# Sink attention: exponentials read from the scores' banks with the peak as bias, and an output projection of three rounded products

### Which function is being tuned?

```python
x = x + _L2_attn_ref(_layernorm(x, axis=-1), ...)

def _L2_attn_ref(hidden_states, Wq, bq, Wk, bk, Wv, bv, Wo, bo, sinks):
    ...
    q = _interleaved_rope(q, cos, sin) * SCALE
    k = _interleaved_rope(k, cos, sin) * SCALE
    k = jnp.repeat(k, groups, axis=2)
    v = jnp.repeat(v, groups, axis=2)
    scores = jnp.einsum('bquh,bkuh->buqk', q, k)
    ...
    sink_logits = jnp.broadcast_to(sinks[None, :, None, None], (b, H, s, 1))
    combined = jnp.concatenate([scores, sink_logits], axis=-1)
    probs = jax.nn.softmax(combined.astype(jnp.float32), axis=-1)
    attn = probs[..., :-1].astype(hidden_states.dtype)
    out = jnp.einsum('buqk,bkuh->bquh', attn, v)
    return jnp.einsum('bquh,uhm->bqm', out, Wo) + bo
```

### What does the change do?

In the sink attention, VectorE no longer subtracts the peak. It makes the peak times -0.125, and ScalarE takes the exponentials head by head, eight instructions a unit, out of the scores' two banks with that as bias; the next scores wait for the exponentials (`exp_done`). The output weights are split once, in four parts, into a high part rounded to fp32r (ScalarE) and the rest (GpSimd); each unit's attention output is split likewise by ScalarE and VectorE. The output projection is then high x high, high x low and low x high, 12 products a unit.

```diff
--- before.py
+++ after.py
@@ -2153,7 +2153,8 @@
     nc, HD = core.nc, 64
     w = core.weights("L2a")
     proj = {n: w[n].rearrange("p (k n) -> p k n", k=KD) for n in "qkv"}
-    wo = w["o"].rearrange("p (m n) -> p m n", m=16)
+    OUT = 4 * D
+    columns = lambda a: slice(a * OUT, (a + 1) * OUT)
     PIECES = [(0, "k"), (0, "q0"), (0, "q1"), (0, "v"), (0, "q2"), (0, "q3"),
               (1, "k"), (1, "q0"), (1, "v"), (1, "q1"), (1, "q2"), (1, "q3")]
     ROPES = [j for j, (_, kind) in enumerate(PIECES) if kind != "v"]
@@ -2163,17 +2164,20 @@
     UNIT_AT, TOTAL_AT, TURN_AT, OUT_AT = 3, 4, 5, 6
     STEPS = OUT_AT + NU
     SHARED = 6
+    WO_AT = [1, 3, 5, 6]
     SM = 3
     block = core.sublayer()
     block.dead = (0, 0)
     sem = lambda n: core.sem(f"L2a_{n}")
-    carve = core.work("L2a")
+    carve, exact_carve = core.work("L2a"), core.exact_work()
+    wo_high, wo_low = exact_carve(4 * OUT), exact_carve(4 * OUT)
+    oT_high, oT_low = exact_carve(2, 512), exact_carve(2, 512)
     s = norm_state(core, "L2a", carve)
     xcur = core.xnT.rearrange("p k b t -> p k (b t)")
     raw, cos_part, sin_part, turned_in = (carve(2, 512) for _ in range(4))
     qT, kT, v = carve(2, 16, P), carve(2, 4, P), carve(2, 512)
-    sm, pT, oT = carve(SM, 2, 512), carve(2, 512), carve(2, 512)
-    peak, sinks, sink_part, total = carve(2, 8), carve(32), carve(2, 8), carve(2, 8)
+    sm, pT = carve(SM, 2, 512), carve(2, 512)
+    peak, peak_neg, sinks, sink_part, total = carve(2, 8), carve(2, 8), carve(32), carve(2, 8), carve(2, 8)
     p_bank, x_bank, s_bank, t_bank, o_bank, y_bank = (
         core.bank[0], core.bank[1], core.bank[2:4], core.bank[4:6], core.bank[6], core.bank[7])
 
@@ -2187,11 +2191,13 @@
     sinks_done = sem("sinks_done")
     piece_made, piece_done, parts_done, roped = sem("piece_made"), sem("piece_done"), sem("parts_done"), sem("roped")
     rope_turned, rope_done = sem("rope_turned"), sem("rope_done")
-    scores_made, peaks, peak_done, moved = sem("scores_made"), sem("peaks"), sem("peak_done"), sem("moved")
+    scores_made, peaks, peak_done, peak_negated = sem("scores_made"), sem("peaks"), sem("peak_done"), sem("peak_negated")
+    wo_high_done, wo_low_done = sem("wo_high_done"), sem("wo_low_done")
     exp_done, summed, total_done, total_inv, p_done = (
         sem("exp_done"), sem("summed"), sem("total_done"), sem("total_inv"), sem("p_done"))
-    p_turned, pT_done, o_made, oT_done, y_made, bias_added = (
-        sem("p_turned"), sem("pT_done"), sem("o_made"), sem("oT_done"), sem("y_made"), sem("bias_added"))
+    p_turned, pT_done, o_made, y_made, y_part, bias_added = (
+        sem("p_turned"), sem("pT_done"), sem("o_made"), sem("y_made"), sem("y_part"), sem("bias_added"))
+    oT_high_done, oT_low_done = sem("oT_high_done"), sem("oT_low_done")
     last_p_done = sem("last_p_done")
     last_pT_done = sem("last_pT_done")
     n_vector, n_gpsimd, n_tensor, n_scalar = normalise(core, s)
@@ -2214,6 +2220,11 @@
                     pool.wait_ge(rope_turned, r - 1)
                 nc.gpsimd.tensor_tensor(turned_in[:, r % 2, :], cos_part[:, r % 2, :], sin_part[:, r % 2, :],
                                         ALU.add).then_inc(roped, 1)
+            if step in WO_AT:
+                a = WO_AT.index(step)
+                pool.wait_ge(wo_high_done, a + 1)
+                nc.gpsimd.tensor_tensor(exact(wo_low[:, columns(a)]), w["o"][:, columns(a)], wo_high[:, columns(a)],
+                                        ALU.subtract).then_inc(wo_low_done, 1)
             if inside(step, TOTAL_AT) and step - TOTAL_AT < NU - 1:
                 u = step - TOTAL_AT
                 pool.wait_ge(total_inv, u + 1)
@@ -2252,7 +2263,7 @@
                     keep_clock(core, 5, 7, D)
                 pe.wait_ge(rope_done, ROPES.index(PIECES.index((i, f"q{a}"))) + 1)
                 if u:
-                    pe.wait_ge(moved, u)
+                    pe.wait_ge(exp_done, u)
                 for m in range(4):
                     for e in range(2):
                         last = nc.tensor.matmul(s_bank[e][:, m * P:(m + 1) * P],
@@ -2289,7 +2300,7 @@
                 if u == NU - 1:
                     keep_clock(core, 3, 0, 0)
                 if u:
-                    pe.wait_ge(oT_done, u)
+                    pe.wait_ge(oT_low_done, u)
                 for e in range(2):
                     if e == 1 and u == NU - 1:
                         pe.wait_ge(last_pT_done, 1)
@@ -2303,12 +2314,25 @@
             if inside(step, OUT_AT):
                 u = step - OUT_AT
                 i, a = u // 4, u % 4
-                pe.wait_ge(oT_done, u + 1)
+                y = (y_bank, x_bank)[i][:, 0:D]
+                turned = lambda part, m: exact(part[:, u % 2, m * P:(m + 1) * P])
+                out_of = lambda part, m: exact(part[:, (4 * a + m) * D:(4 * a + m + 1) * D])
+                pe.wait_ge(oT_high_done, u + 1)
+                if i == 0:
+                    pe.wait_ge(wo_low_done, a + 1)
                 for m in range(4):
-                    last = nc.tensor.matmul((y_bank, x_bank)[i][:, 0:D], oT[:, u % 2, m * P:(m + 1) * P], wo[:, 4 * a + m, :],
-                                            start=(a == 0 and m == 0), stop=(a == 3 and m == 3))
-                if a == 3:
-                    last.then_inc(y_made, 1)
+                    nc.tensor.matmul(y, turned(oT_high, m), out_of(wo_high, m), start=(a == 0 and m == 0), stop=False)
+                    nc.tensor.matmul(y, turned(oT_high, m), out_of(wo_low, m), start=False, stop=False)
+                pe.wait_ge(oT_low_done, u + 1)
+                for m in range(4):
+                    last = nc.tensor.matmul(y, turned(oT_low, m), out_of(wo_high, m), start=False, stop=(a == 3 and m == 3))
+                last.then_inc(y_made if a == 3 else y_part, 1)
+
+    def units_read(eng, u):
+
+        eng.wait_ge(y_part, u + 1 - (u + 1) // 4)
+        if u % 4 == 3:
+            eng.wait_ge(y_made, (u + 1) // 4)
 
     @block.scalar
     def _(act):
@@ -2332,12 +2356,22 @@
             if inside(step, TURN_AT):
                 u = step - TURN_AT
                 act.wait_ge(o_made, u + 1)
-                nc.scalar.copy(oT[:, u % 2, :], o_bank[:, :]).then_inc(oT_done, 1)
+                if u >= 2:
+                    units_read(act, u - 2)
+                nc.scalar.activation(exact(oT_high[:, u % 2, :]), o_bank[:, :], ACT.Copy).then_inc(oT_high_done, 1)
             if inside(step, UNIT_AT):
                 u = step - UNIT_AT
-                act.wait_ge(moved, u + 1)
-                nc.scalar.activation(sink_part[:, u % 2, :], sink_part[:, u % 2, :], ACT.Exp, scale=0.125)
-                nc.scalar.activation(sm[:, u % SM, :, :], sm[:, u % SM, :, :], ACT.Exp, scale=0.125).then_inc(exp_done, 1)
+                act.wait_ge(peak_negated, u + 1)
+                if u >= SM:
+                    act.wait_ge(p_turned, u - SM + 1)
+                for e in range(2):
+                    for m in range(4):
+                        nc.scalar.activation(sm[:, u % SM, e, m * P:(m + 1) * P], s_bank[e][:, m * P:(m + 1) * P], ACT.Exp,
+                                             bias=peak_neg[:, u % 2, 4 * e + m:4 * e + m + 1], scale=0.125)
+                nc.scalar.activation(sink_part[:, u % 2, :], sink_part[:, u % 2, :], ACT.Exp, scale=0.125).then_inc(exp_done, 1)
+            if step in (0, 1, 2, 4):
+                a = (0, 1, 2, 4).index(step)
+                nc.scalar.activation(exact(wo_high[:, columns(a)]), w["o"][:, columns(a)], ACT.Copy).then_inc(wo_high_done, 1)
 
     @block.vector
     def _(dve):
@@ -2392,15 +2426,14 @@
             nc.vector.tensor_tensor(peak[:, u % 2, :], peak[:, u % 2, :], sink, ALU.max).then_inc(peak_done, 1)
             dve.wait_ge(peak_done, u + 1)
             nc.vector.tensor_tensor(sink_part[:, u % 2, :], sink, peak[:, u % 2, :], ALU.subtract)
-
-        def subtract_peak(u):
-            if u >= SM:
-                dve.wait_ge(p_turned, u - SM + 1)
-            for e in range(2):
-                last = nc.vector.tensor_tensor(fours(sm[:, u % SM, e, :]), fours(s_bank[e][:, :]),
-                                               peak[:, u % 2, 4 * e:4 * e + 4].unsqueeze(2).to_broadcast([P, 4, P]),
-                                               ALU.subtract)
-            last.then_inc(moved, 1)
+            nc.vector.tensor_scalar(peak_neg[:, u % 2, :], peak[:, u % 2, :], -0.125, None, ALU.mult).then_inc(peak_negated, 1)
+
+        def low_output(u):
+            dve.wait_ge(oT_high_done, u + 1)
+            if u >= 2:
+                units_read(dve, u - 2)
+            nc.vector.tensor_tensor(exact(oT_low[:, u % 2, :]), o_bank[:, :], oT_high[:, u % 2, :],
+                                    ALU.subtract).then_inc(oT_low_done, 1)
 
         def invert_total(u):
             dve.wait_ge(exp_done, u + 1)
@@ -2413,7 +2446,7 @@
             nc.vector.reciprocal(total[:, u % 2, :], total[:, u % 2, :]).then_inc(total_inv, 1)
 
```

(7 more changed lines are left out.)

### What did one profiled run look like?

One profiled execution on the slowest core, in us unless ns is written; L12 is line 12 of the kernel. 1 busy time (PEld: TensorE's weight loads), 2 busy tenths in 40 slices (PEclk: granted clock), 3 DMA queues, 4 the chain that ended last, 5 costly groups with the idle time before them and its releaser, 6 DMA issues. The chain is left out here.

```text
span 579.0 us, 10558 instructions; the slowest of 8 cores (573.5 to 579.0 us)
## 1 busy us (share of the span) xinstructions
PE 529.3 (91%) x3762; PEld 443.1 (77%) x3762; DVE 369.8 (64%) x997; ACT 327.4 (57%) x721; POOL 260.5 (45%) x233
## 2 busy tenths in 40 slices
PE   5899997899999889999989999998899798889997
PEld 5899995555599889997457898993556477789997
DVE  4487766899555546667784452447988736465554
ACT  7677755899476455553455765522334524266663
POOL 2555542111267444440697753423344203148873
PEclk9899999799989989999999999899999998999999
DMA  8991006800093191000700000933000029900000
GB/s 227 321 329 41 2 1 185 271 1 2 2 310 136 57 333 57 3 1 0 256 1 2 0 1 13 350 122 126 1 1 1 0 85 314 354 30 2 2 2 19
DMA packets 4355, 57.33 MB, mean 99 GB/s; under 512 B 592, under 2 KB 976, under 8 KB 2128
## 3 DMA queue, kind: packets, MB, share of 16 engines
q1 hardware_dynamic: 4304, 56.66, 29.4%
HBM read 56.40 MB, written 0.26 MB: 98 GB/s over the span
## 5 line engine op out<-in xcount | busy, mean ns | idle before, releaser
L1159 POOL TENSOR_TENSOR exact_parts<-arena,exact_parts 128x768 fp32r<-128x768 f32 x39 | 72.0, 1852 | 28.9 <-ACT exact_parts L1177 15.3
L240 POOL TENSOR_TENSOR norm_small<-norm_small 128x1 f32<-128x1 f32 x24 | 13.9, 583 | 89.2 <-DVE norm_small L233 89.2
L1211 PE MATMUL bank<-exact_parts 128*128 128x256 f32 x156 | 41.9, 290 | 0.0
L1212 PE MATMUL bank<-exact_parts 128*128 128x256 f32 x156 | 41.6, 288 | 0.0
L220 PE MATMUL bank<-const_sb 128*128 128x128 f32 x230 | 31.3, 282 | 4.7 <-DMA const_sb<-in_const 4.7
L220 PEld LDWEIGHTS bank<-const_sb 128*128 128x128 f32 x230 | 29.5, 196 | 6.7 <-DMA const_sb<-in_const 4.7
L1177 ACT ACTIVATE exact_parts<-arena 128x768 fp32r<-128x768 f32 x39 | 32.5, 839 | 0.0
L1217 PE MATMUL bank<-exact_parts 128*128 128x256 f32 x156 | 31.7, 288 | 0.4 <-POOL exact_parts L1159 0.4
L455 PE MATMUL bank<-exact_parts 128*128 128x256 f32 x96 | 27.4, 305 | 3.7 <-ACT arena L592 1.9
L1212 PEld LDWEIGHTS bank<-exact_parts 128*128 128x128 f32 x156 | 30.7, 197 | 0.0
L1211 PEld LDWEIGHTS bank<-exact_parts 128*128 128x128 f32 x156 | 30.6, 196 | 0.0
(11 more groups left out here) (406 smaller groups left out, 1817.4 us busy)
## 6 DMA issues: line engine op xcount, KB each, us to landing
arena<-in_w_L3f SPq DMA_DIRECT2D x1, 9616.0 KB, 37.1
arena<-in_w_L0a SPq DMA_DIRECT2D x7, 1280.0 KB, 22.4
arena<-in_w_L2a SPq DMA_DIRECT2D x1, 6800.0 KB, 24.9
arena<-in_w_L1a SPq DMA_DIRECT2D x1, 6280.0 KB, 22.6
arena<-in_w_L1x SPq DMA_DIRECT2D x1, 6272.0 KB, 22.7
arena<-in_w_L0f SPq DMA_DIRECT2D x1, 6088.0 KB, 23.8
arena<-in_w_L1f SPq DMA_DIRECT2D x1, 3608.0 KB, 13.7
arena<-in_w_L3sel SPq DMA_DIRECT2D x1, 1408.0 KB, 8.3
```

The lines of the kernel that those rows point to most:

```text
L1159: nc.gpsimd.tensor_tensor(exact(wl[:, i % LOW_SLOTS, :]), chunk_w[:, order[i], :], wh[:, i % SLOTS, :], ALU.subtract).then_inc(wl_done, 1)
L1211: nc.tensor.matmul(banks[n], high[:, n * KD + k, :], xh[:, k, :], start=(k == 0), stop=False)
L1212: nc.tensor.matmul(banks[n], high[:, n * KD + k, :], xl[:, k, :], start=False, stop=False)
```

### What were the times without the change?

| | value |
|---|---|
| timed runs, median (lowest to highest) | 590.76 us (580.17 to 592.18), 3 runs |
| the profiled execution's own time | 580.78 us |
| its span on the slowest core | 579.0 us |
| PE busy | 529.3 us (91%) |
| DVE busy | 369.8 us (64%) |
| ACT busy | 327.4 us (57%) |
| POOL busy | 260.5 us (45%) |
| a rounded product of 256 columns elsewhere (L1211), mean of one | 290 ns |
| sink attention, first rotation to last output | about 398 to 471 us of the span |

### What was predicted before the run?

TensorE, full in the sink attention's loop, would wait for ScalarE's exponentials (7.20 to about 8.6 us a unit). Unit terms sum to +6.4, splitting up to 0.5: about 7 above 580.2 and 580.8, so 587 us, range 581 to 598.

### Did it help?

Change in run time: +1.9%.

The changed kernel is slower. The ratio of its time to the time before is 1.0191 with a 95% interval from 1.0131 to 1.0251. Its two undisturbed runs took 593.52 and 592.66 us, those of before 580.17 and 581.02. (Two of the four runs of each kernel were 8 us and more above the other two, in the kernel after with a lowered clock on two to six cores; they are left out of the ratio, while the medians of all four, 597.70 and 585.89 us, hold them too.) The four times alone give 1.0215, which lies inside that interval.

The account below looks back on a forecast made before the run.

Parts of the forecast that it names:

- within 2%: Whole kernel: the outcome that its time changes by no more than 2% either way, chance 0.82.
- The main cause, which was foreseen: Sink attention loop: scores' banks free only after ScalarE's last exponential, behind its copy; scores to scores 7.20 to about 8.6 us.
- the one after them: Sink attention, the unit after the first two: claimed +2.3 us.
- the step with two projections: Sink attention, the unit whose step holds two output projections: claimed -0.6 us.
- the three units behind it: Sink attention, after two projections: two units of +1.4 us, then the first without a projection, +1.3.
- The output projection's gain is hidden: Sink attention loop: TensorE gains 0.4 to 0.5 us a unit, but inside ScalarE's part, so it does not show.
- The first two units +0.6: Start of the sink attention's loop: the first two units together add 0.6 us.
- GpSimd's splitting of the weights adds up to 0.5: Early in the sink attention: GpSimd's splitting of the output weights adds at most 0.5 us.
- +0.5: End of the sink attention: the second of the two units without a projection adds 0.5 us.
- low part ahead of the last probabilities +0.4: End of the sink attention: VectorE's low part, made before the last probabilities, adds 0.4 us.
- last two output projections -0.9: End of the sink attention: the last two output projections go from 3.7 to 2.8 us, -0.9.
- The way to the other side: Sink attention: exponentials 0.16 us apart take 1.4 us, loop stays near 7.3, kernel not slower at 580 us.

### Why the prediction had the direction right and the size wrong

The prediction was 587 us, about 7 us more than the lowest timed run and the profiled one, 580.2 and 580.8, which it counted from in place of the median of 590.76 (beside that median 587 reads as a gain); measured were 592.7 and 593.5, a ratio of 1.019 (1.013 to 1.025). The time lay inside the range of 581 to 598, but the change costs about 12 us, not 7. The interval of the ratio lies on both sides of 2%, where the prediction gave 0.82 to "within 2%". The stage below is the sink attention, from the addition of the output bias to x to the second addition of the projection to x; it took 78.3 us before and 92.4 after, medians of the eight cores.

**The main cause, which was foreseen.** The exponentials of a unit now read the scores' banks, so the next scores must wait for the last of them. ScalarE takes them behind two copies which themselves wait for TensorE. Before, in the middle units, VectorE's subtraction had freed the banks by the time TensorE wanted them. With this part of the change alone the kernel took 591.9 to 593.6 us (ratio 1.018), and the stage 88.7 us in place of 78.3: 10.4 of the 14.1 us by which the median stage grew. The other part alone, the new output projection with its splitting of the weights, gave 587.8 to 593.2 us and 86.5 us for the stage, 8.2 more. The two losses overlap; with the exponentials moved ahead of the copies and GpSimd's subtractions left out, 0.2 us remain. In the middle units the distance from scores to scores was predicted as 8.6 us and is 8.3, against 7.2 before. The eight exponentials were put at 2.3 us and take 2.18.

The Trainium skill, page "ScalarE: Activation LUTs", section "What ACT_TABLE_LOAD costs", gives an instruction with a pointer bias about 280 ns and 0.833 ns per column, with about 93 ns of overlap between neighbours. By that, one of 128 columns takes 387 ns and they follow each other at 294 as an estimate. The trace has 392 ns for one, and eight in 2.18 us are (2.18 - 0.39) / 7 = 0.256 us apart, so here the measured pace is the shorter one.

**The sum beside one core.** On the changed kernel's least disturbed core the stage grew by 11.2 us, where the prediction's terms make 6.9. The first scores came 1.7 us later (put at no more than 0.5, for the splitting), the next two units took 2.9 more (0.6), the one after them 1.9 (2.3), the step with two projections 1.4 more (0.6 less), the three units behind it 1.1 each (1.4, 1.4 and 1.3), the rest nothing (nothing). The other cores lost up to 5 us more. The failed terms are taken one by one below.

**The output projection's gain is hidden: right for the middle units.** The twelve products start 0.12 us apart, 1.4 us in all, where the old ones took 1.9, and TensorE then waits 1.33 us for ScalarE. The gain shows only where the exponentials don't hold the banks that long, with their old form or moved ahead of the copies: then scores follow scores at 6.9 us, 0.3 under the 7.2 of before.

**"The first two units +0.6": wrong, 2.3.** With only the exponentials changed the third scores came 25.8 us into the stage, before 23.5. The step that failed took the early exponentials to begin as soon as the peak is there. ScalarE's order has the copy of a rotated piece ahead of them also in the first units; the exponentials began 1.05 us after their peak, and TensorE waited 1.8 and then 2.9 us.

**The step with two projections, "-0.6": not what came, though the step alone does that.** Without the splitting, on a core at full clock there, it took 8.6 us against 9.3 before. In the changed kernel GpSimd's fourth subtraction and the lowered clock fell into it, and it took 10.2 to 10.8.

**"GpSimd's splitting of the weights adds up to 0.5": wrong, and the largest miss.** The sum gave no working for it and left out what it does to VectorE. An instruction of VectorE with two inputs from SBUF stood still while GpSimd's subtraction ran: 2.37 us for a product that takes 0.69, and 2.25 for a subtraction of eight numbers that takes 0.17. With the exponentials moved ahead, leaving out GpSimd's four subtractions shortens the stage from 86.8 to 78.5 us, and the four instructions of VectorE held beside them account for 7.1 of the 8.3. With the exponentials where the change has them it shortens the stage from 92.4 to 88.3, since part of the wait is then hidden behind the other one. That it is VectorE's stall and not GpSimd's own queue is read from the trace, where GpSimd waited 1.30 us for VectorE after its first subtraction; no run separates the two. The Trainium skill, page "SBUF — State Buffer", section "Who interferes with whom", says that VectorE and GpSimd share one pair of ports that is locked for a whole instruction, and that an operation of VectorE with two SBUF inputs contends with one of GpSimd that reads SBUF. The trace agrees: beside the two-input stalls above, an addition of a bank and an SBUF tensor took its usual 0.69 us next to the same subtraction.

**TensorE's clock: not in the sum at all.** Where TensorE had waits of 2.5 to 3.1 us the granted clock fell from 1.00 to a mean of 0.83 over stretches of 10 us, with the first five stretches of the stage low on three cores; before there was one such stretch on three of the eight cores and none on the others. In records it is TensorE at 1.2 in place of 2.4 GHz for a part of the stretch: scores in 2.08 us for 1.16. With identity products in the waits the three cores that kept the full clock took 89.1 to 89.2 us for the stage; the changed kernel's cores took up to 94.5. The clock is thus up to 5 us of the loss on a core. It comes with each part of the change alone. With the exponentials moved ahead and no splitting, six of the eight cores kept 1.00 through the stage. Of the first stretch of the stage, low on five cores of the changed kernel before any new wait (1.5 to 1.8 us each), the cause stays open.

**The end of the stage, "+0.5, low part ahead of the last probabilities +0.4, last two output projections -0.9": right in sum.** That is nothing, and from the last scores to the last addition are 18.3 us before and after.

**The way to the other side** of the forecast was that short exponentials follow each other at 0.16 us. They don't; at 0.256 the loop stays over 8 us. What does bring the time back is the exponentials ahead of the two copies together with no subtraction on GpSimd (which leaves out the low part of the weights): 78.5 us for the stage and 579.9 to 581.1 us for the kernel. The order alone gave 86.8 us and 589.3 and 590.7 us.

### What carries over to other kernels?

When an engine takes over the reading of a PSUM bank, the bank's release (the moment from which TensorE may overwrite it) moves to that engine's place in its own program: ask what stands ahead of it there and what that waits for, in every step of the pipeline and not only in the steady one. Add work to an idle GpSimd only after asking which instructions of VectorE read two SBUF operands meanwhile. And a new wait of 2 to 3 us on a full TensorE can cost more than itself, since the work behind it can run at half the clock, as the scores did here (2.08 us for 1.16).

### What did the runs show of the hardware?

- A VectorE instruction of 0.17 us (eight columns, two SBUF inputs) took 2.25 us beside a GpSimd subtraction of 2.36 us. VectorE's reductions with one input and its additions from a bank kept their times (1.29 us for the two peaks, 0.69).
- Eight exponentials of 128x128 from PSUM, each with its own bias, take 2.18 us, one of 128x1024 from SBUF 1.05.
- Two losses of 10.4 us (only the exponentials changed) and 8.2 us (only the projection changed, 86.5 - 78.3) make 14.1 together: they overlap in one loop, so undoing one part alone (5.9 or 3.7 us back) shows less than it costs alone.
